# Decoder kernel: q and k rounded by VectorE's int32 write, context and weight loads on SyncE, new instruction orders and dummy matmuls

**Profiler page.** One profiled execution on the slowest core, in us unless ns is written; L12 is line 12 of the kernel. 1 busy time (PEld: TensorE's weight loads), 2 busy tenths in 40 slices (PEclk: granted clock), 3 DMA queues, 4 the chain that ended last, 5 costly groups with the idle time before them and its releaser, 6 DMA issues.

```text
span 203.0 us, 5132 instructions; the slowest of 8 cores (200.8 to 203.0 us)
## 1 busy us (share of the span) xinstructions
PE 184.3 (91%) x1909; PEld 150.3 (74%) x1909; DVE 160.8 (79%) x383; ACT 128.7 (63%) x313; POOL 80.8 (40%) x114
## 2 busy tenths in 40 slices
PE   0099899999999999999989998999898899999993
PEld 0057767976579799889878887988654669988981
DVE  0939999979599976899988798989546798998573
ACT  2165489477758577778749999635379313557481
POOL 5300997122925165345452337334422012432153
PEclk9999999999999999999999999999999999999999
DMA  6999999800066973689999850000000000000001
GB/s 119 250 243 395 273 302 375 285 5 0 12 186 173 271 272 84 165 226 256 272 334 349 271 145 12 3 3 0 0 0 3 3 0 2 3 0 0 3 2 52
DMA packets 9752, 27.15 MB, mean 134 GB/s; under 512 B 1280, under 2 KB 2368, under 8 KB 9024
## 3 DMA queue, kind: packets, MB, share of 16 engines
q1 hardware_dynamic: 9440, 26.60, 44.2%
q10 hardware_dynamic: 288, 0.23, 0.4%
HBM read 26.56 MB, written 0.26 MB: 132 GB/s over the span
## 4 chain that ended last, share of the span: by engine, by line
PE 48%; DVE 25%; ACT 11%; issue 7%; DMA 4%; POOL 3%; ACTq 0%; DVEq 0%
PE PS L593 11%; PE PS L627 5%; PE PS L366 5%; DMA ctxs<-ctx_in_dram 4%; PE PS L656 4%; PE PS L681 3%; DVE wreg L1683 3%; PE PS L696 3%; DVE E L1673 2%; ACT values L982 2%; PE PS L643 2%; DVE st L1671 2%; PE PS L524 2%; POOL hid L1548 2%; PE PS L664 2%
## 5 line engine op out<-in xcount | busy, mean ns | idle before, releaser
L593 PE MATMUL PS<-xT_hi,wreg 128*128 128x128 f16 (+1 forms) x376 | 48.1, 241 | 0.1
L1548 POOL TENSOR_TENSOR hid<-hid 128x256 f16<-128x256 f32 x33 | 27.9, 852 | 37.9 <-ACT hid L982 37.8
L593 PE MATMUL PS<-xT_lo,wreg 128*128 128x128 f16 (+1 forms) x188 | 40.1, 241 | 0.0
L593 PEld LDWEIGHTS PS<-xT_hi,wreg 128*128 128x128 f16 x376 | 32.6, 98 | 2.4 <-ACT wreg L982 0.4
L1683 DVE SCALAR_TENSOR_TENSOR wreg<-stage,wreg 128x768 f16<-128x768 f32 x33 | 31.6, 973 | 1.2 <-ACT wreg L982 1.2
L982 ACT ACTIVATE wreg<-stage 128x768 f16<-128x768 f32 x33 | 26.7, 835 | 1.5 <-DMA stage<-experts_dram 1.4
L627 PE MATMUL PS<-wreg,hid 128*128 128x256 f16 x198 | 26.0, 273 | 1.1 <-POOL hid L1548 1.1
L982 ACT ACTIVATE hid<-hid 128x256 f16<-128x256 f32 (+1 forms) x45 | 16.6, 384 | 13.4 <-PE PS L627 6.6
L627 PEld LDWEIGHTS PS<-wreg,hid 128*128 128x128 f16 x198 | 18.6, 98 | 3.9 <-POOL hid L1548 1.6
L1482 POOL TENSOR_TENSOR rstds<-rstds,nhalf 128x1 f32<-128x1 f32 x12 | 8.2, 680 | 32.5 <-DVE rstds L1663 32.3
L366 PE MATMUL PS<-cst,E 128*128 128x128 f32 x68 | 10.6, 289 | 10.3 <-ACT E L982 9.7
(11 more groups left out here) (211 smaller groups left out, 417.4 us busy)
## 6 DMA issues: line engine op xcount, KB each, us to landing
stage<-experts_dram SPq DMA_DIRECT2D x33, 384.0 KB, 6.1
wreg<-ffn_w_dram SPq DMA_DIRECT2D x6, 384.0 KB, 7.8
wreg<-wq_dram SPq DMA_DIRECT2D x2, 1024.0 KB, 15.3
wreg<-woT_dram SPq DMA_DIRECT2D x2, 1024.0 KB, 16.9
wreg<-wkcqT_dram SPq DMA_DIRECT2D x2, 768.0 KB, 13.5
wreg<-l0w_dram SPq DMA_DIRECT2D x4, 256.0 KB, 8.2
kq<-picks_dram SPq DMA_DIRECT2D x2, 512.0 KB, 4.7
wreg<-wqrT_dram SPq DMA_DIRECT2D x4, 192.0 KB, 9.8
```

What stands on the lines that cost most here:

```text
L593: last = pe.matmul(out, w16[:, w + off:w + off + P], xT[:, c, lo:hi], start=(k == 0), stop=(k == 5))
L1548: pool.tensor_tensor(b_lo[p % 2], b_h[p % 2], b_hi[p % 2], ALU.subtract).then_inc(S.h_lo, 1)
```

**Starting point.**

| | us |
|---|---|
| median of 3 runs (lowest to highest) | 204.38 (203.98 to 205.8) |
| profiled execution, its own time | 204.74 |
| its span, slowest core (all cores) | 203.0 (200.8 to 203.0) |
| PE busy | 184.3 (91%) |
| DVE busy | 160.8 (79%) |
| ACT busy | 128.7 (63%) |
| POOL busy | 80.8 (40%) |

**Task.**

```python
def act_quant(x):
    scale = 127.0 / jnp.clip(jnp.max(jnp.abs(x), axis=-1, keepdims=True), EPS)
    return jnp.clip(jnp.round(x * scale), -128.0, 127.0) / scale
def bit_linear(x, W):
    s = jnp.clip(jnp.mean(jnp.abs(W)), EPS)
    return x @ (jnp.clip(jnp.round(W / s), -1.0, 1.0) * s).T
xq = act_quant(x)
q = act_quant(heads(bit_linear(xq, Wq)))    # 16 heads of 16
k = act_quant(heads(bit_linear(xq, Wk)))
v = act_quant(heads(bit_linear(xq, Wv)))
w = act_quant(softmax(q @ k.T / math.sqrt(D)))
y = act_quant(w @ v)                        # then act_quant(bit_linear(y, Wp))
```

**Patch.** The context's load moves from ScalarE's queue to SyncE's, behind x. The loads of three layer-0 matrices become one, with one semaphore. `quantize_qk` writes its product as int32, ScalarE's new step `qk_integers` copies that to float32 in place, and GpSimd keeps the last multiplication alone. The step lists of all engines are reordered, and the number and places of `keep_warm` change (24 such matmuls before, 38 after).

```diff
         def _(sp):
             sp.dma_start(x[:], x_in).then_inc(S.x_loaded, 16)
-            for m in range(3):
-                sp.dma_start(l0raw[:, m], l0w[:, m]).then_inc(l0_loaded[m], 16)
+            sp.dma_start(ctxs[:], ctx_in).then_inc(S.ctx_loaded, 16)
+            sp.dma_start(l0raw[:, 0:3], l0w[:, 0:3]).then_inc(l0_loaded[0], 16)
...
# TensorE's list
+            keep_warm(1, 6)
             context_T(0)
-            keep_warm(6, 6)
+            keep_warm(1, 6)
+            context_T(1)
+            keep_warm(9, 6)
             weight_sums(0, 2, 0)
-            context_T(1)
+            keep_warm(3, 6)
             attention_xT(0)
-            keep_warm(4, 6)
+            keep_warm(1, 6)
+            attention_xT(1)
+            keep_warm(1, 6)
             weight_sums(2, 3, 1)
-            keep_warm(2, 6)
+            keep_warm(1, 6)
             fold_g_piece(0)
-            attention_xT(1)
             attention_qk(0)
             attention_qk(1)
+            fold_g_piece(1)
             fold_t_piece(0)
-            keep_warm(1, 6)
+            keep_warm(2, 6)
+            attention_v(0)
+            keep_warm(3, 6)
             weight_sums(3, 4, 2)
             keep_warm(2, 6)
-            attention_v(0)
-            keep_warm(1, 6)
-            fold_g_piece(1)
-            fold_a_piece(0)
             qkT(0, 0)
             attention_v(1)
-            keep_warm(1, 6)
+            fold_a_piece(0)
+            keep_warm(3, 6)
+            qkT(1, 0)
             fold_t_piece(1)
-            qkT(1, 0)
+            scores(0, 0)
             fold_n_piece(0)
-            scores(0, 0)
...
# ScalarE
-                act.dma_start(ctxs[:], ctx_in).then_inc(S.ctx_loaded, 16)
...
             def magnitude(m):
-                act.wait_ge(l0_loaded[m], 16)
+                act.wait_ge(l0_loaded[m // 3], 16)
...
+            def qk_integers(u):
+                act.wait_ge(S.a_qkmul, u + 1)
+                copy(E[u][:, 0:2 * D], E[u][:, 0:2 * D].bitcast(I32)).then_inc(S.a_qkint, 1)
...
             context_out(1)
+            cross_values(0)
             magnitude(0)
             magnitude(1)
+            magnitude(2)
             context_T(0)
-            magnitude(2)
+            context_T(1)
+            cross_values(1)
             attention_xT(0)
-            context_T(1)
-            cross_values(0)
+            attention_xT(1)
             fold_g_copy(0)
-            attention_xT(1)
+            fold_t_copy(0)
+            qk_integers(0)
             magnitude(3)
-            fold_t_copy(0)
             fold_g_copy(1)
+            qk_integers(1)
...
# GpSimd
             def dequantize_qk(u):
                 ints = E[u][:, 0:2 * D]
-                pool.wait_ge(S.a_qkmul, u + 1)
-                pool.tensor_scalar(ints, ints, 1.0, MAGIC, ALU.mult, ALU.add).then_inc(S.a_qkint, 1)
-                pool.wait_ge(S.a_qkint, 2 * u + 1)
-                pool.tensor_scalar(ints, ints, 1.0, -MAGIC, ALU.mult, ALU.add).then_inc(S.a_qkint, 1)
-                pool.wait_ge(S.a_qkint, 2 * u + 2)
+                pool.wait_ge(S.a_qkint, u + 1)
                 pool.tensor_tensor(g16(qkv[u][:, 0:2 * D], HD), g16(ints, HD), b3(T[u].dq48[:, 0:2 * HEADS], HD), ALU.mult).then_inc(S.a_qkv, 1)
...
             clear()
-            identities()
             rsqrt(0, S.a_var, 1, S.a_rstd)
             rsqrt(1, S.a_var, 2, S.a_rstd)
+            identities()
...
# VectorE
             def quantize_qk(u):
-                quantize_heads(u, 0, 2, psW[u][:, 0:2 * D], E[u][:, 0:2 * D], S.a_qk_ps, "qk").then_inc(S.a_qkmul, 1)
+                quantize_heads(u, 0, 2, psW[u][:, 0:2 * D], E[u][:, 0:2 * D].bitcast(I32), S.a_qk_ps, "qk").then_inc(S.a_qkmul, 1)
...
             ternary(2)
+            head_scales(1)
             head_scales(0)
-            head_scales(1)
             quantize_qk(0)
             quantize_qk(1)
+            thresholds(3, 4, 3)
+            out_scale()
             quantize_v(0)
-            thresholds(3, 4, 3)
             quantize_v(1)
             attention_less_max(0, 0)
             attention_less_max(0, 1)
...
             attention_less_max(1, 1)
             probs_sums(0, 1)
-            ternary(3)
             probs_sums(1, 0)
             probs_scales(0)
+            probs_sums(1, 1)
             quantize_y(0)
-            probs_sums(1, 1)
-            out_scale()
             probs_scales(1)
+            ternary(3)
             quantize_y(1)
...
```

More of the change, by code:

```diff
@@ L791, in _ @@
             fold_n_piece(6)
+            keep_warm(1, 2)
             moe_xT(0, 0)
+            keep_warm(1, 6)
             fold_a_piece(6)
+            logits(0)
             keep_warm(1, 6)
-            logits(0)
             fold_t_piece(7)
@@ L808, in _ @@
             expert_in(3)
+            routing_in(2)
             expert_out(0)
-            routing_in(2)
+            routing_in(3)
             expert_in(4)
-            routing_in(3)
             expert_in(5)
+            routing_in(4)
+            expert_in(6)
             expert_out(1)
             expert_out(2)
-            routing_in(4)
-            expert_in(6)
+            routing_in(5)
             expert_in(7)
-            routing_in(5)
             expert_out(3)
-            expert_out(4)
             routing_in(6)
             expert_in(8)
+            routing_in(7)
+            expert_out(4)
+            routing_in(8)
             expert_out(5)
-            routing_in(7)
-            routing_in(8)
+            routing_in(9)
             expert_in(9)
             expert_out(6)
-            routing_in(9)
             expert_in(10)
             expert_in(11)
-            latent_kvT(0)
+            routing_in(10)
+            expert_in(12)
             expert_out(7)
+            routing_in(11)
+            routing_in(12)
             expert_out(8)
-            routing_in(10)
-            routing_in(11)
-            expert_in(12)
             expert_in(13)
@@ L846, in _ @@
             expert_in(15)
+            expert_out(11)
+            expert_out(12)
+            expert_in(16)
             routing_in(15)
-            expert_out(12)
-            latent_kvT(1)
-            expert_in(16)
+            routing_in(16)
             expert_in(17)
-            routing_in(16)
             expert_out(13)
             expert_out(14)
+            routing_in(17)
+            latent_kvT(0)
             expert_in(18)
-            routing_in(17)
             routing_in(18)
             expert_in(19)
+            expert_in(20)
             expert_out(15)
-            expert_in(20)
             routing_in(19)
             expert_out(16)
+            routing_in(20)
             expert_in(21)
-            routing_in(20)
+            expert_out(17)
             routing_in(21)
-            expert_out(17)
             expert_out(18)
             expert_in(22)
+            expert_out(19)
+            latent_kvT(1)
             expert_in(23)
-            expert_out(19)
             routing_in(22)
+            routing_in(23)
             expert_out(20)
-            routing_in(23)
+            expert_out(21)
             expert_in(24)
-            expert_out(21)
+            routing_in(24)
+            expert_in(25)
+            expert_in(26)
             expert_out(22)
-            expert_in(25)
-            routing_in(24)
             expert_out(23)
@@ L881, in _ @@
             routing_in(26)
-            expert_in(26)
             expert_in(27)
-            expert_out(24)
             expert_in(28)
             routing_in(27)
-            expert_in(29)
+            expert_out(24)
             expert_out(25)
             routing_in(28)
+            expert_in(29)
+            expert_out(26)
+            expert_in(30)
             routing_in(29)
-            expert_in(30)
-            expert_out(26)
+            expert_out(27)
+            expert_out(28)
+            routing_in(30)
             expert_in(31)
-            expert_out(27)
-            routing_in(30)
-            expert_out(28)
             expert_in(32)
@@ L1272, in _ @@
             cross_exp(0, 0, 1)
-            split_hi(3)
             fold_g_copy(6)
+            split_hi(1)
+            fold_t_copy(5)
             cross_copy(1, 0)
-            split_hi(4)
-            fold_t_copy(5)
+            cross_copy(0, 1)
             cross_exp(1, 0, 0)
             cross_exp(1, 0, 1)
+            split_hi(2)
+            split_hi(3)
+            fold_n_copy(5)
             fold_a_copy(5)
-            cross_copy(0, 1)
             cross_exp(0, 1, 0)
             cross_exp(0, 1, 1)
+            split_hi(4)
             cross_copy(1, 1)
             split_hi(5)
-            split_hi(6)
-            fold_n_copy(5)
             cross_exp(1, 1, 0)
@@ L1307, in _ @@
             gate(2)
+            hidden_hi(1)
             routing_T(1)
+            gate(3)
             split_hi(8)
-            hidden_hi(1)
-            gate(3)
-            hidden_hi(2)
             split_hi(9)
             gate(4)
-            gate(5)
-            hidden_hi(3)
```

(173 more changed lines are left out.)

129 lines of the change are left out of this document (60 added, 69 removed).

**Outcome.** Run time went down by 0.72%.

The changed kernel takes 203.42 us (median of 20 runs, 202.4 lowest) against 204.94 us for the kernel before (20 runs): ratio 0.9928, 95% interval 0.9909 to 0.9947, so 0.7% faster. In some executions of any of these kernels the cores of one die show a lower granted clock than the others and the time is some per cent longer; the ratios leave these out. The profiled execution took 204.1 us, its slowest core 202.1 us (203.0 before).

The account below looks back on a forecast made before the run. The prediction saw the first 34 us bound by a chain of waits from context DMA over dummy matmuls to VectorE, and mere reordering behind it. 204.4 - 1.8 - 0.5 - 0.5 = 201.6 us, between 199.2 and 204.4.

Parts of the forecast that it names:

- Thresholds 1.8 us earlier, through context and weights landing sooner: Opening: context lands near 5.5 us, merged weights about 8.7, so thresholds come at about 11.4 instead of 13.2 us.
- the nine dummies: Opening: nine dummy matmuls behind context transposes at 6.9 us, 0.43 us each, end at 10.8, ahead of the thresholds.
- 33.66 us for the first attention softmax: Opening: VectorE has hardly a gap from 13.2 us until the first attention softmax at 33.66.
- A gain in the opening reaches the end one for one: Whole kernel, unstated: the opening's 1.8, 0.5 and 0.5 us are subtracted in full from 204.4 us.
- The other orders at zero: Remaining reordered steps, new expert orders included: worth zero, plus or minus 1.5 us.
- The rounding is worth nothing directly: Opening attention: GpSimd loses two 0.62 us passes per tile, but its product finishes long before VectorE takes scores at 27.65.
- 0.5 us from less overlap of GpSimd and VectorE: Opening attention: less overlap after the rounding leaves GpSimd may take some 0.5 us off a VectorE step.
- The small step that the forecast named: Opening, VectorE: a step that took 0.99 us where its twin took 0.20, expected to shrink by some 0.5 us.
- 0.5 us from the last ternary weights' new place: Opening, VectorE: the last ternary weights, 1.4 us, now stand behind the first tile's y, gaining perhaps 0.5 us.
- The feared way to slower: Merged load completes only at about 11 us, thresholds at 13.6, new expert orders lose 2 us: 207 us; slower 0.10.

**Why the prediction was right in direction and too large.**

The forecast was 201.6 us, 2.8 us faster; measured were 1.5 us (0.7%, interval 0.5 to 0.9%). The direction held, and the size was about half. All of the forecast's terms lie in the opening, the steps ahead of the experts: 1.8 us for earlier thresholds, 0.5 for less overlap of GpSimd and VectorE, 0.5 for a later place of the last ternary weights. They were to reach the end in full. Together they brought 1.3 us in the mean over the cores (first expert matmul at 70.02 instead of 71.35 us), and even that does not simply reach the end.

The main cause of the measured outcome: behind the earlier start stands an expert order that would be 1.7 us shorter, but the loads of expert weights do not come correspondingly earlier. With those loads halved, the stage took 70.2 us on every core of the changed kernel and 71.9 on every one of the kernel before; with full loads it took 70.6 to 74.0 and 72.1 to 73.0. In the mean over the cores the change could have brought 1.3 + 1.7 = 3.0 us, and later weights took back 1.35 of them. The slowest core sets the time, and on core 3 the stage grew from 72.9 to 73.9 us. That the 1.5 us in the end are near the 1.3 us of the opening is luck: a gain that the forecast put at zero and a loss that it did not have about cancel.

**Thresholds 1.8 us earlier, through context and weights landing sooner.** Right in mechanism and, on the core that was read, in size: 13.20 to 11.23 us, that is 1.97, with the context landed at 5.03 and the magnitudes starting at 8.24. The forecast had the nine dummies end at 10.8 us and the thresholds start at 11.4; before the change 0.26 us lay between the two, which gives 11.1. (It also took 33.66 us for the first attention softmax; that is the first on the chain, and ScalarE's first ran at 29.10.) What failed is taking that core for all: on the other seven the context had landed at 7.3 to 7.8 us instead of 9.1, their thresholds began at 11.3 to 11.8 us, and the mean gain was 1.15 us. With the loads alone put into the old kernel the thresholds came 1.5 us earlier and the kernel's time did not change (ratio 1.001).

**A gain in the opening reaches the end one for one.** This step, unstated in the sum, failed. With the new opening and the old expert order behind it the first expert matmul came 1.3 us earlier, the expert stage took 1.0 us longer, and the kernel's time did not change (ratio 1.002, interval 0.998 to 1.006). TensorE is busy for 91% of the span, and yet the expert stage is held up by the arrival of weights on the slow cores: there ScalarE waited 3.3 us for loads on core 3 after the change, 1.4 before.

**The other orders at zero.** This was put at nothing, give or take 1.5 us, without a reason, and it does not hold for the experts: with the loads halved the new expert order took 1.7 us less than the old one, and with full loads it made the cores differ by 3.4 us in this stage, the old one by 1.0. Behind the experts it held: 57.8 us before and after.

**The rounding is worth nothing directly.** Wrong for the kernel in which it stands. It was argued from the old order, where GpSimd's product for the first tile was done 5 us before VectorE took that tile's scores. In the new order GpSimd works on the cross attention's keys between the two tiles and is on the chain. With GpSimd's two rounding passes put back there, the first expert matmul came 2 us later on the cores that kept their clock, and the kernel took 1.5% more than before the change, 2.1% more than with it.

**0.5 us from less overlap of GpSimd and VectorE.** It did not come. The small step that the forecast named took 0.98 us before and 0.17 after, but another small product of VectorE (L1758) took 0.72 us beside GpSimd's multiplication and 0.13 alone, so the blocking moved from one step to others: VectorE's run from the scaling of q to the last of v took 9.7 us before and after. The Trainium skill, SBUF — State Buffer, section "Who interferes with whom", calls the port pair that VectorE and GpSimd share "an exclusive lock", and says that an instruction of VectorE with two inputs in SBUF contends with one of GpSimd that reads it. The trace agrees: the product ended at 19.61 us and GpSimd's instruction at 19.57.

**0.5 us from the last ternary weights' new place.** Consistent with the trace, but not shown by itself: from the thresholds to the first step on y (the attention's output) core 3 took 23.4 us before and 23.0 after, and other steps moved in that stretch too. Nor did it reach the experts: there core 3 was 1.9 us earlier than before, no more than at its thresholds (1.97).

**The dummies.** The change has 37 of these matmuls instead of 24, and in the forecast they had no term but the nine that hold the thresholds. They do more: without ten of them between the q and k product and the first scores, 30 of 64 core spans had a clock under 0.99 (0 of 96 with them), and the ratio was 1.002, so all that the change brings was gone. On one core that had idled 1.24 us there TensorE's granted clock fell to 1.2 GHz as the idle time ended, and its first expert matmul came at 77.2 us instead of some 70. The Trainium skill, TensorE: Matmul & The Clock Gate, section "Part 1: The HAM clock gate (the "warmup" mystery)", says that "the default state is throttled, and activity releases the throttle". The runs agree: dummies at 7.1 us, among the first matmuls, came 0.43 us apart, and those at 17.8 us 0.22.

**The feared way to slower.** It was that the merged load of three weight matrices lands only at 11 us and that the new expert orders lose 2 us to waits. The load was there at 8.2 us. The waits did come on the slow cores, and lengthened their expert stage by 1 us.

Open is why the expert loads land sooner on some cores than on others; only their size was varied. After the change the median load took 5.6 us from issue to landing on the two quickest cores (1 and 4) and 6.1 to 6.7 on the others, and before it 5.3 to 6.3 over all eight.

**What to carry to other kernels.**

Before adding up what an opening gains, ask what bounds the stage behind it on every core: a load that does not start earlier takes the gain back, and halving its bytes shows how much. Read an opening on all cores, since the slowest core of one execution may owe its place to the very delay that the change removes. A step with slack in one order has none in the next, so a forecast for a kernel with new orders is made from the new order. And where TensorE waits in an opening, the fall of its clock can cost more than the wait: here some 7 us behind a wait of 1.24.

**What the runs showed of the hardware.**

- With ten dummies fewer, TensorE on core 4 worked without a gap from 13.41 to 17.28 us, idled 1.24 us, and at about 18.9 us its granted clock fell from 1.00 to 0.50; from 24 to 45 us it was granted 0.63. Cores 0 and 1, which idled 0.74, 1.24 and 0.94 us in that stretch of the opening, kept 1.00. So a core may escape it: of 64 core spans 34 kept a mean clock of 0.99 or more.
- VectorE's multiplication with an int32 output took 0.69 us for 128x512 elements, as with a float32 output before; ScalarE's copy from int32 to float32 took 0.63 us.
- Nine dummies at 7.1 us were issued 0.427 us apart (3.84 us for nine) though the clock of that stretch is given as 1.00; three at 17.8 us came 0.215 apart ((0.81 - 0.38) / 2). In the first microseconds of this trace the distances between matmuls tell the rate, and the clock that the windows view prints does not.
- The expert stage with halved loads repeated within 0.05 us over eight cores in each kernel; all of its spread, 3.4 us with full loads, came with the arrival of data.
